# Splitting q and k on GpSimd, and one negation for four row maxima

## What was changed

ScalarE writes q and k from PSUM, with the bias, whole into the tile that held lo. GpSimd makes hi by a rounding copy and lo by a subtraction in place. The projections' banks come free by ScalarE alone. The layer norm goes from VectorE (steps 3 and 4) to GpSimd (steps 4 and 5), the residual sum to steps 6 and 7, and the statistics of both tiles to step 2. VectorE negates four heads' maxima at once, after the fourth, and the exponentials of heads 0 and 1 wait for that. GpSimd's order in a step and the loads of x follow suit.

```diff
-            def stage_hi(q, which, f):
+            def stage_out(q, which, f):
...
-                e.activation(stage[:, 0, f, :], p_proj[:, f % 2, 0:QT], ACT.Identity,
-                             bias=bias[:, which, f:f + 1]).then_inc(s_phi, 1)
+                e.activation(stage[:, 1, f, :], p_proj[:, f % 2, 0:QT], ACT.Identity,
+                             bias=bias[:, which, f:f + 1]).then_inc(s_pout, 1)
...
                 if n % (2 * KT) >= 2:
-                    w.wait_ge(s_plo, n - 1)
+                    w.wait_ge(s_pout, n - 1)
...
-                w.wait_ge(s_negm, 2 * s + pair + 1)
+                w.wait_ge(s_negm, s + 1)
...
-            def stage_lo(q, which, f):
-                w.wait_ge(s_phi, 2 * KT * q + KT * which + f + 1)
-                e.scalar_tensor_tensor(out=stage[:, 1, f, :], in0=p_proj[:, f % 2, 0:QT],
-                                       scalar=bias[:, which, f:f + 1], in1=stage[:, 0, f, :].bitcast(F32),
-                                       op0=ALU.add, op1=ALU.subtract).then_inc(s_plo, 1)
...
-            def neg(s, pair):
+            def neg(s):
                 q, T = divmod(s, NT)
-                two = slice(2 * pair, 2 * pair + 2)
-                w.wait_ge(s_masked, s * QH + 2 * pair + 2)
-                e.tensor_scalar(neg_max[:, q % 2, T, two], row_max[:, q % 2, T, two], -SCALE, None,
+                w.wait_ge(s_masked, s * QH + QH)
+                e.tensor_scalar(neg_max[:, q % 2, T, :], row_max[:, q % 2, T, :], -SCALE, None,
                                 ALU.mult).then_inc(s_negm, 1)
...
                     masked(s + 1, 3)
+                if more:
+                    neg(s + 1)
...
-                if T < 4 and ahead:
-                    stage_lo(q + 1, T // 2, 2 * (T % 2) + 1)
-                if more:
-                    neg(s + 1, 1)
                 if q + 2 < NQ:
-                    if T in (0, 1):
-                        norm_stats((q + 2) * TPQ + T)
                     if T == 2:
+                        for tt in range((q + 2) * TPQ, (q + 3) * TPQ):
+                            norm_stats(tt)
                         norm_scale(q + 2)
-                    if T in (3, 4):
-                        layer_norm((q + 2) * TPQ + T - 3)
...
+            def stage_split(q, which, f):
+                n = 2 * KT * q + KT * which + f
+                hi, lo = stage[:, 0, f, :], stage[:, 1, f, :]
+                w.wait_ge(s_pout, n + 1)
+                e.tensor_copy(hi.bitcast(F32R), lo).then_inc(s_phi, 1)
+                w.wait_ge(s_phi, n + 1)
+                e.tensor_tensor(lo.bitcast(F32R), lo, hi, ALU.subtract).then_inc(s_plo, 1)
...
             def step(s):
                 q, T = divmod(s, NT)
                 ahead = q + 1 < NQ
-                late_add(s)
+                if ahead and T < 4:
+                    for f in range(2 * (T % 2), 2 * (T % 2) + 2):
+                        stage_split(q + 1, T // 2, f)
+                if ahead and T >= 4:
+                    copy_q(q + 1, T - 4)
                 if T == 4 and ahead:
                     scatter_slots(q + 1)
                 if q + 2 < NQ:
-                    if T == 2:
+                    if T == 3:
                         newton_steps(q + 2)
-                    if T in (3, 4):
-                        residual((q + 2) * TPQ + T - 3)
+                    if T in (4, 5):
+                        layer_norm((q + 2) * TPQ + T - 4)
+                    if T in (6, 7):
+                        residual((q + 2) * TPQ + T - 6)
                 if T == 1 and 0 < q <= NQ or T == 5 and q < NQ:
                     normalize(s - 2)
-                if ahead and T >= 4:
-                    copy_q(q + 1, T - 4)
+                late_add(s)
```

More of the change, by code:

```diff
@@ L149, in build @@
         ks = [sb1(f"ks{i}", [96, CH, QT], F32R) for i in range(2)]
-        stage = sb1("stage", [P, 2, KT, QT], F32R)
+        stage = sb1("stage", [P, 2, KT, QT])
         bias_v = sb1("bias_v", [P, E])
@@ L225, in build @@
         s_xturn, s_xhi, s_xlo = sem("s_xturn"), sem("s_xhi"), sem("s_xlo")
-        s_proj, s_phi, s_plo = sem("s_proj"), sem("s_phi"), sem("s_plo")
+        s_proj, s_pout, s_phi, s_plo = sem("s_proj"), sem("s_pout"), sem("s_phi"), sem("s_plo")
         s_projv, s_vadd, s_vst = sem("s_projv"), sem("s_vadd"), sem("s_vst")
@@ L320, in project_v @@
                 w.wait_ge(s_wlo, 3 * KT)
-                w.wait_ge(s_plo, 2 * KT * (q + 1) - 1 + t)
+                w.wait_ge(s_pout, 2 * KT * (q + 1) - 1 + t)
                 for i in range(3 * KT):
@@ L684, in step @@
                 if T < 4 and ahead:
-                    stage_hi(q + 1, T // 2, 2 * (T % 2))
+                    stage_out(q + 1, T // 2, 2 * (T % 2))
                 if T == 0 and ahead:
@@ L692, in step @@
                 if T < 4 and ahead:
-                    stage_hi(q + 1, T // 2, 2 * (T % 2) + 1)
+                    stage_out(q + 1, T // 2, 2 * (T % 2) + 1)
                 turned(s, 0)
@@ L704, in attention_done @@
                 w.wait_ge(s_masked, NS * QH)
-                w.wait_ge(s_negm, NS * 2)
+                w.wait_ge(s_plo, 2 * KT * NQ)
                 w.wait_ge(s_turn, len(turn_list))
@@ L756, in act_program @@
             for f in range(KT):
-                stage_hi(0, 0, f)
+                stage_out(0, 0, f)
             weights_hi(1)
             for f in range(KT):
-                stage_hi(0, 1, f)
+                stage_out(0, 1, f)
             weights_hi(2)
@@ L810, in norm_scale @@
                                 ALU.add).then_inc(s_seed, 1)
[L812 to L820, removed]
             def weights_lo(i):
@@ L980, in step @@
                     choose(q + 1)
-                if more:
-                    neg(s + 1, 0)
-                if T < 4 and ahead:
-                    stage_lo(q + 1, T // 2, 2 * (T % 2))
-                elif T in (5, 6) and ahead:
+                if T in (5, 6) and ahead:
                     v_add(q + 1, T - 5)
@@ L1082, in dve_program @@
             norm_scale(0)
-            for tt in range(TPQ):
-                layer_norm(tt)
             weights_lo(0)
@@ L1087, in dve_program @@
                 x_lo(tt)
-            for f in range(KT):
-                stage_lo(0, 0, f)
             weights_lo(1)
-            for f in range(KT):
-                stage_lo(0, 1, f)
             weights_lo(2)
@@ L1097, in dve_program @@
             norm_scale(1)
-            for tt in range(TPQ, 2 * TPQ):
-                layer_norm(tt)
             for t in range(TPQ):
@@ L1109, in dve_program @@
                 masked(0, 2 * pair + 1)
-                neg(0, pair)
+            neg(0)
             for s in range(NS - 2):
@@ L1197, in newton_steps, with layer_norm @@
                     n += 4
+            def layer_norm(tt):
+                q, j = divmod(tt, TPQ)
+                w.wait_ge(s_newton, 12 * (q + 1))
+                if q:
+                    w.wait_ge(s_xturn, tt - TPQ + 1)
+                    w.wait_ge(s_xnst[j], 16 * q)
+                    w.wait_ge(s_resadd, tt - TPQ + 1)
+                e.tensor_scalar(xn[:, j, :], res[:, tt % XR, :], moments[:, j, 0:1], rstd[:, j:j + 1], ALU.subtract,
+                                ALU.mult).then_inc(s_xn, 1)
             def residual(tt):
@@ L1313, in pool_program @@
             for tt in range(TPQ):
+                layer_norm(tt)
+            for tt in range(TPQ):
                 residual(tt)
+            for which in range(2):
+                for f in range(KT):
+                    stage_split(0, which, f)
             newton_steps(1)
             for tt in range(TPQ, 2 * TPQ):
+                layer_norm(tt)
+            for j in range(4):
+                copy_q(0, j)
+            for tt in range(TPQ, 2 * TPQ):
                 residual(tt)
-            copy_q(0, 0)
             scatter_slots(0)
-            for j in range(1, 4):
-                copy_q(0, j)
             for s in range(NS - 1):
@@ L1374, in move @@
                             dst[row * D:(row + 1) * D, 8 * half + c4:8 * half + c4 + 5:4, :].bitcast(F32),
-                            stage[c4 * D:(c4 + 1) * D, part, 2 * half:2 * half + 2, :].bitcast(F32),
+                            stage[c4 * D:(c4 + 1) * D, part, 2 * half:2 * half + 2, :],
                         ).then_inc(landed[half], 16)
@@ L1436, in step @@
                         store_v(q + 1)
[L1437 to L1440, removed]
+                if T in (6, 7) and q + 2 < NQ:
+                    norm_out((q + 2) * TPQ + T - 6)
+                if T == 0 and 0 < q < NQ - 2:
+                    for tt in range((q + 2) * TPQ, (q + 3) * TPQ):
+                        load_x(tt)
                 late_store(s)
@@ L1475, in sp_program @@
             double(0, 1)
+            store_v(0)
+            w.wait_ge(s_wlo, KT)
+            fetch_v(0)
             for tt in range(TPQ, 2 * TPQ):
@@ L1478, in sp_program @@
                 load_x(tt + TPQ)
-            store_v(0)
```

(2 more changed lines are left out.)

## The computation

```python
xn = _layernorm(x, axis=-1)
# attention: 16 heads of 32, window of 128 to either side
q = (x @ Wq.T + bq).reshape(b, H, s, D)
k = (x @ Wk.T + bk).reshape(b, H, s, D)
v = (x @ Wv.T + bv).reshape(b, H, s, D)
mask = (j >= i - W_SIZE) & (j < i + W_SIZE)
scores = jnp.where(mask, qk, 0.0) * scale
probs = jax.nn.softmax(scores, axis=-1)
out = jnp.einsum('bhij,bhjd->bhid', probs, v)
...
# routed layer: 32 experts, top 1, capacity 1.25
y = jnp.einsum('ecf,efh->ech', jax.nn.silu(g) * u, w_down)
...
x = x + attention(xn) + ffn(xn)
```

## The kernel as it stood

| | |
|---|---|
| time, median of 3 runs | 2495.11 us (2490.39 to 2505.52) |
| profiled execution, its own time | 2505.02 us |
| span of its profile | 2503.3 us, granted clock 0.978 |
| busy share of the span: TensorE, VectorE, ScalarE, GpSimd | 93%, 76%, 57%, 46% |
| chain that ended last: TensorE, VectorE, issue, ScalarE | 63%, 26%, 4%, 2% |

### One profiled run, no edit

One profiled execution on the slowest core, in us unless ns is written; L12 is line 12 of the kernel. 1 busy time (PEld: TensorE's weight loads), 2 busy tenths in 40 slices (PEclk: granted clock), 3 DMA queues, 4 the chain that ended last, 5 costly groups with the idle time before them and its releaser, 6 DMA issues.

```text
span 2503.3 us, 54614 instructions
## 1 busy us (share of the span) xinstructions
PE 2324.8 (93%) x19764; PEld 2026.8 (81%) x19764; DVE 1901.7 (76%) x5079; ACT 1425.5 (57%) x3790; POOL 1153.7 (46%) x1309
## 2 busy tenths in 40 slices
PE   6999899999999999999999998997999999999998
PEld 5887788777888777878788777876889899898897
DVE  5989989888888988998889899885555545555553
ACT  2666666666666666666666666664344444444442
POOL 4233533443343353344334335224766667666663
PEclk9999999999999999999999999987999999999999
DMA  6545644665464574466446457455666566565561
GB/s 175 115 114 131 199 114 112 166 163 123 122 181 116 133 201 106 109 169 170 119 122 183 117 129 208 96 138 180 211 201 216 180 206 214 179 207 199 186 213 56
DMA packets 359117, 393.03 MB, mean 157 GB/s; under 512 B 170686, under 2 KB 236350, under 8 KB 356800
## 3 DMA queue, kind: packets, MB, share of 16 engines
q1 hardware_dynamic: 336832, 339.30, 49.3%
q0 software_dynamic: 22016, 50.24, 6.0%
HBM read 196.50 MB, written 105.01 MB: 120 GB/s over the span
## 4 chain that ended last, share of the span: by engine, by line
PE 63%; DVE 26%; issue 4%; ACT 2%; SPq 2%; DMA 2%; POOL 1%; DVEq 0%; POOLq 0%; ACTq 0%
DVE prob L927 13%; PE p_proj L314 11%; PE p_score L541 9%; PE p_turn L541 9%; PE p_proj L563 7%; PE p_turn L400 6%; PE p_proj L324 4%; PE p_score L386 4%; PE p_att L563 3%; PE p_att L417 3%; DVE neg_max L937 3%; PE p_misc L366 2%; DVE den L956 2%; PE p_misc L514 2%; DVE xt L839 1%
## 5 line engine op out<-in xcount | busy, mean ns | idle before, releaser
L656 ACT ACTIVATE prob<-prob,neg_max 128x384 f32<-128x384 f32 (+1 forms) x1024 | 593.5, 582 | 231.2 <-DVE neg_max L937 226.9
L927 DVE CUSTOM_DVE_ANT_0 prob<-p_score,mask 128x384 f32<-128x384 f32 x768 | 574.6, 823 | 95.2 <-PE p_score L386 95.1
L400 PE MATMUL p_turn<-ident,prob 128*128 128x128 f32 x2816 | 441.4, 280 | 65.0 <-ACT prob L656 65.0
L400 PEld LDWEIGHTS p_turn<-ident,prob 128*128 128x128 f32 x2816 | 335.0, 143 | 110.0 <-ACT prob L656 76.5
L314 PE MATMUL p_proj<-xt,wt 128*128 128x256 f32 x3072 | 388.6, 282 | 9.0 <-DVE xt L839 7.0
L314 PEld LDWEIGHTS p_proj<-xt,wt 128*128 128x128 f32 x3072 | 379.9, 190 | 16.3 <-issue 16.3
L386 PE MATMUL p_score<-ks,qn 96*128 96x384 f32 (+1 forms) x1024 | 329.1, 386 | 49.3 <-DVE row_max L927 44.1
L1242 POOL TENSOR_TENSOR ao<-far_e,rden 128x128 f32<-128x128 f32 x256 | 94.3, 399 | 608.2 <-DVE far_e L967 608.2
L670 ACT ACTIVATE probT<-p_turn 128x512 f32<-128x512 f32 x448 | 261.8, 585 | 137.3 <-PE p_turn L400 137.3
L541 PE MATMUL p_score<-xe,wsplit 128*128 128x320 f32 x1536 | 253.8, 314 | 2.5 <-DVE hid L1061 1.3
L1222 POOL CAST qn<-q_land 96x1024 fp32r<-96x1024 f32 x128 | 251.9, 1989 | 0.0
(11 more groups left out here) (135 smaller groups left out, 3921.0 us busy)
## 6 DMA issues: line engine op xcount, KB each, us to landing
q_land<-stage SPq DMA_DIRECT2D x512, 64.0 KB, 2.0
ks<-stage SPq DMA_DIRECT2D x512, 64.0 KB, 2.1
wraw<-in_L_ffn_w_gate SPq DMA_DIRECT2D x32, 1024.0 KB, 5.7
wraw<-in_L_ffn_w_up SPq DMA_DIRECT2D x32, 1024.0 KB, 6.7
wraw<-in_L_ffn_w_down SPq DMA_DIRECT2D x32, 1024.0 KB, 5.2
res<-in_L_attn_x SPq DMA_DIRECT2D x64, 256.0 KB, 4.6
sum_rows<-res SPq DMA_DIRECT2D x64, 256.0 KB, 2.6
xn_rows<-xn SPq DMA_DIRECT2D x64, 256.0 KB, 2.9
```

The source lines that it names most:

```text
L400: m = e.transpose(p_turn[:, n % 2, g * P:(g + 1) * P], prob[:, (s * QH + g) % SR, jj * P:(jj + 1) * P], ident[:])
L656: a = e.activation(prob[:, slot, 0:wd], prob[:, slot, 0:wd], ACT.Exp, bias=neg_max[:, par, T, g:g + 1], scale=SCALE, accum_out=row_sum[:, ...
L927: e.tensor_tensor_reduce(prob[:, slot, 0:CH * wd].rearrange("p (t c) -> p c t", c=CH), p_score[:, g % 2, 0:CH * wd].rearrange("p (c t) -> ...
```

## On the chip

Slower: a run takes 4.8% more time than it did.

The change made the kernel slower: 2,614.88 us (2,600.31 to 2,625.74) beside 2,492.75 us. Over all runs of both the ratio is 1.0475, with a 95% interval of 1.0414 to 1.0536. That is 122.1 us, or 3.8 us in each of the 32 blocks. The profiled execution has a span of 2,621.7 us. The experts' part is as long as it was: the last exponentials of the attention start 119.5 us later (1,820.6 us in place of 1,701.1 us), and the span is 118.4 us longer. The loss lies in the attention.

A forecast was written before the change was run, and what follows sets the result against it. TensorE and VectorE, both nearly full, were taken to bound the attention, VectorE's work mattering only as TensorE idles for it. A gain of 2.0 less 1.7 us a block gave about 2,487 us, range 2,435 to 2,540 us.

The forecast's parts named there:

- the price of moving work to GpSimd: Attention: GpSimd takes over some 12 us a block; busy 79.53 of 206 us, it has room; nothing charged.
- The strongest way to slower: Steps 3, 4, 6, 7: exponentials' chain sets period, GpSimd delays the single negation; 1.2 us a block, 2,530 us.
- The order of the exponentials: Steps 7 and 4: all four exponentials follow the last maximum, TensorE waits longer; 1.2 and 0.5 us charged a block.
- The relief of VectorE: Steps 0, 1 and 5: a freer VectorE returns most of TensorE's remaining idle time, about 2 us a block.
- the sum of gain and order: Attention block: 2.0 us gain less 1.7 us for the exponentials' order, 0.3 us less, 10 us over 32 blocks.

## Looking back

### Why the prediction was wrong

The prediction was 2,487 us, no change, with a range up to 2,540 us. The kernel took 2,614.88 us, 122.1 us more than before.

**The main cause.** VectorE's negation of the row maxima, a tensor-scalar instruction from SBUF to SBUF, waits for nearly all of the GpSimd instructions that it meets here. The change gave GpSimd about 13 us more to do in a block of eight steps (30.61 us busy in place of 17.55 us; the attention has 32 blocks of some 50.6 us before), and in steps 5 to 7 this stands in unbroken runs. The single negation of step 6 then took 4.38 us for four numbers per partition, all exponentials of step 7 stood behind it, and TensorE's first transposition of them waited 4.66 us, where it had waited 1.17 us before. With the negation made by a reduction on the same engine in the same place, which took 156 to 159 ns every time beside the same GpSimd instructions, the kernel took 2,501.90 us, and the kernel before, timed along with it, 2,497.20 us. With the negation on ScalarE it took 2,500.18 us. So the wait cost 2,614.88 - 2,501.90 = 113 us, nearly all of the loss. With the negation in pairs of heads, as before the change, the same move from VectorE to ScalarE was worth 2,548.66 - 2,419.20 = 129 us.

The Trainium skill, in SBUF, Who interferes with whom, says that VectorE and GpSimd share one pair of SBUF ports as an exclusive lock, that a tensor-scalar instruction can take it and that a reduction does not. The trace agrees on both: 170 to 7,031 ns for the one, 156 to 159 ns for the other.

**The step that failed** was the price of moving work to GpSimd. The prediction put 12 us a block on an engine that "has room", and its sum charged nothing for that; the eight negations that stayed in a block were left at the length they had. But the 310 ns that it read as a negation's duration were a mean: in that stretch of the kernel before the median was 168 ns and the longest 1,885 ns, and that longest one ended with a copy of q on GpSimd. A mean almost twice its median, on an instruction whose size never changes, was the wait showing itself. GpSimd had room in time; VectorE's negation had none beside it.

**The strongest way to slower** was named, GpSimd delaying the one negation on the path, but priced at 1.2 us a block, for 2,530 us. It was 113 / 32 = 3.5 us a block, since most of the waits last as long as GpSimd's run does, and the granted clock fell behind them. That fall was in no term: after 4.66 us without work TensorE had the lower of its two levels (0.50, 1.2 GHz) in the stretches up to 894 us and the upper one from 896 us, as these stretches of the kernel after show (columns: busy us of TensorE's matmuls, its weight loads, VectorE, ScalarE and GpSimd, granted clock, DMA):

```profile
889.50:892.00 2.50, 1.31 (x6) 1.31 (x7) 0.84 (x5) 2.50 (x10) 0.00 (x0) 0.50 1.31 226
892.00:894.00 2.00, 2.00 (x26) 1.60 (x28) 1.96 (x7) 1.05 (x3) 0.00 (x0) 0.50 0.30 112
894.00:896.00 2.00, 2.00 (x20) 1.62 (x13) 1.57 (x5) 1.78 (x9) 0.00 (x0) 0.67 0.00 0
896.00:898.00 2.00, 2.00 (x19) 2.00 (x18) 0.71 (x4) 0.47 (x1) 0.47 (x2) 1.00 0.00 0
```

**The order of the exponentials**, all of which now follow the last maximum, was charged at 1.7 us a block: the mechanism was right, the size low. Alone, on the kernel before, taking the negation after the fourth maximum cost 66 us, 2.1 us a block. Each of the two steps without projections waited 1.0 us more, where 1.2 and 0.5 us were charged. Part of that was won back, as forecast: between 200 and 1,500 us TensorE's waits for exponentials rose from 49.6 to 92.1 us, and its waits for row maxima fell from 33.8 to 12.1 us. The term lacked the clock here too. One block of that run, and one of the kernel before:

```profile
799.18:851.55 52.37, 47.73 (x472) 41.55 (x472) 45.01 (x135) 33.57 (x104) 17.60 (x29) 0.97 0.47 112
```

```profile
830.50:881.13 50.63, 47.09 (x472) 40.59 (x472) 45.30 (x143) 33.91 (x104) 17.55 (x29) 1.00 0.51 120
```

Of the 1.74 us by which the block is longer, 0.64 us are the same 472 matmuls at a granted clock of 0.97 in place of 1.00. With the negation on ScalarE the same order cost 2,500.18 - 2,419.20 = 81 us, 2.5 us a block (two sets of runs, with the kernel before at 2,498.16 and 2,497.20 us).

**The relief of VectorE** was put at 2 us a block, and TensorE's waits bear that out: those that ended with what VectorE makes (row maxima, far_e, xt) came to 46.5 us between 200 and 1,500 us in the kernel before and to 1.9 us in the kernel after, some 1.8 us a block. No run has the relief alone. With the work on GpSimd, the negations in pairs and off VectorE, the kernel took 2,419.20 us, 78 us or 2.4 us a block under the kernel before; part of this is the old kernel's own wait (1.86 us in step 6), which goes as well, and the runs do not part the two. In that run another wait stands out, which the prediction did not have either: between 200 and 1,500 us TensorE waited 27.7 us, in six places, for the transfer that brings k, where the kernel before had 3.1 us in one. That the split on GpSimd delays it is likely and not shown.

So the sum of gain and order, about nothing, came out as forecast (2,501.90 us beside 2,497.20 us). That it came out so well is in part luck, since the order cost more than was charged and the relief brought more. What the sum left out was the wait between the two engines. (As they are put, the prediction's terms add up to 2,485 us and its way to slower to 2,525 us; the differences change nothing.)

What stays open: why one negation sat through three GpSimd instructions (4.38 us) while another, 6 us earlier, was let in at the end of a copy, before the norm that followed it (0.49 us). The kind of GpSimd's instruction seems to matter: with the negation in pairs on VectorE and the rest as changed, 23 of the 39 negations that began while GpSimd's norm ran, and more than 0.2 us before its end, ended before it did, after 103 to 297 ns. No run tried that by itself.

### What to carry to other kernels

Before work goes to an idle GpSimd, look at VectorE's small SBUF-to-SBUF instructions on the path: compare their longest and median durations with GpSimd's timeline, since a mean far above the median was here a wait for the other engine. Where such an instruction must stay, try another form (here a negating reduction, 157 ns) or another engine (ScalarE, 206 ns). And batching four small instructions into one is no gain where it makes the first half of the next stage wait for the last: here that alone cost 66 us.

### What the runs showed of the hardware

- A wait for GpSimd can outlast the instruction that runs at its start: in the kernel after, a negation took 4.38 us through three instructions of 1.26, 1.91 and 1.25 us with no gap between them. The Trainium skill, in SBUF, Who interferes with whom, has the lock held for one whole instruction; this trace shows a longer wait.
- It is the instruction's kind that waits, not VectorE: among the same GpSimd work the masked maxima, which read one operand from PSUM, kept their mean (826 ns over 700 to 920 us of the kernel after, 822 ns over 700 to 910 us before), while a scalar-tensor-tensor instruction on 128x2 numbers from SBUF (slot_of) took 1,535 ns on average of the four in that stretch, where it had taken 161 ns.
- The layer norm of 128x512 took 2,079 ns on GpSimd and 539 ns on VectorE; the split of 256 columns took 397 + 734 ns, less than the 1.3 us that the prediction estimated.
